# Edge stage of a two-layer graph transformer: one-hot comparisons that read lane and partition numbers from PSUM, with two banks for the edge sums

### What does this kernel compute?

```python
def gt_layer(x, ntype, etype, src, dst, Wk, Wq, Wv, Wa, Watt, Wmsg, pri, skip, g, b):
    ...
    kw = kT[src, :, etype]
    m = vT[src, :, etype]
    a = jnp.einsum('ehd,ehd->eh', kw, q[dst]) * pri[:, etype].T / SQRT_D
    att = edge_softmax(a, dst, n)
    msg = (m * att[:, :, None]).reshape(-1, H * HS)
    hag = jax.ops.segment_sum(msg, dst, num_segments=n)
    ...
h = x
for l in range(L):
    h = gt_layer(h, ...)
return _layernorm(x + h @ ff_w + ff_b)
```

### What was edited?

A bank of PSUM, `fixed_ps`, is filled once in each edge stage with `lane` (128 columns) and `part` (one column). `of_rank` comes from a comparison of two tensors, `local_b` in SBUF and `part` broadcast from PSUM, in place of the comparison of a tensor with a number for each partition. `to_rank` comes from the same comparison as before with `lane` read from PSUM as the first operand. The bank is taken from `sum_ps`, which has two; the semaphores and counts of the batches follow. Lines below L1108 move down by 4 to 8.

```diff
-        UB = 3
+        UB, SB = 3, 2
         batches = [(a, min(a + UB, CT)) for a in range(0, CT, UB)]
+        PER = len(batches) // SB
...
-        sum_ps = ps(st, "sum_ps", [P, 3, 512])
+        sum_ps = ps(st, "sum_ps", [P, SB, 512])
+        fixed_ps = ps(st, "fixed_ps", [P, 512])
+        lane_ps, part_ps = fixed_ps[:, 0:P], fixed_ps[:, P:P + 1]
...
             def spread_ranks(dve, c, b, i):
                 dve.wait_ge(s_loc[b], (i + 1) * 16)
                 for q in range(4):
-                    dve.tensor_scalar(of_rank[:, b, q * QT:(q + 1) * QT, :].rearrange("p t e -> p (t e)"),
-                                      local_b[:, b, q * QT * P:(q + 1) * QT * P], part[:], None, ALU.is_equal).then_inc(s_of[b], 1)
+                    dve.tensor_tensor(of_rank[:, b, q * QT:(q + 1) * QT, :].rearrange("p t e -> p (t e)"),
+                                      local_b[:, b, q * QT * P:(q + 1) * QT * P], part_ps.broadcast_to([P, QT * P]), ALU.is_equal
+                                      ).then_inc(s_of[b], 1)
...
-                dve.tensor_tensor(to_rank[:, b, q * QT:(q + 1) * QT], lane[:].unsqueeze(1).broadcast_to([P, QT, P]),
+                dve.tensor_tensor(to_rank[:, b, q * QT:(q + 1) * QT], lane_ps.unsqueeze(1).broadcast_to([P, QT, P]),
...
+                dve.tensor_copy(lane_ps, lane[:]).then_inc(s_fixed, 1)
+                dve.tensor_copy(part_ps, part[:]).then_inc(s_fixed, 1)
+                dve.wait_ge(s_fixed, 2)
...
-                            elif n % 3 == 2:
-                                act.wait_ge(s_sum[2], c + 1)
+                            elif n % SB == SB - 1:
+                                act.wait_ge(s_sum[SB - 1], c * (PER - 1) + n // SB + 1)
                             else:
-                                act.wait_ge(s_sum[n % 3], c * 2 + n // 3 + 1)
+                                act.wait_ge(s_sum[n % SB], c * PER + n // SB + 1)
...
-                            pe.wait_ge(s_sumc[n % 3], ONE + c * 2 + n // 3)
+                            pe.wait_ge(s_sumc[n % SB], ONE + c * PER + n // SB)
```

More of the change, by code:

```diff
@@ L1110, in program @@
         sums = sb(st, "sums", [P, 2, CT, REC])
-        UB = 3
+        UB, SB = 3, 2
         batches = [(a, min(a + UB, CT)) for a in range(0, CT, UB)]
+        PER = len(batches) // SB
+        assert len(batches) % SB == 0
         qe_ps = ps(st, "qe_ps", [P, CT * D])
         turn_ps = ps(st, "turn_ps", [P, 4, P])
-        sum_ps = ps(st, "sum_ps", [P, 3, 512])
+        sum_ps = ps(st, "sum_ps", [P, SB, 512])
+        fixed_ps = ps(st, "fixed_ps", [P, 512])
+        lane_ps, part_ps = fixed_ps[:, 0:P], fixed_ps[:, P:P + 1]
         with nc.Block() as block:
@@ L1121, in program @@
                  "exp", "prob", "pcol", "used", "ends", "endsd", "out", "go"))
-            s_win = sem("e_win")
+            s_win, s_fixed = sem("e_win"), sem("e_fixed")
             if not l:
@@ L1126, in program @@
             s_pv = [[sem(f"e_pv{b}{q}") for q in range(4)] for b in range(2)]
-            s_sum = [sem(f"e_sum{k}") for k in range(3)]
-            s_sumc = [sem(f"e_sumc{k}") for k in range(3)]
+            s_sum = [sem(f"e_sum{k}") for k in range(SB)]
+            s_sumc = [sem(f"e_sumc{k}") for k in range(SB)]
             fwd_d = start_d[0:EP].rearrange("(c t e) -> c t e", t=CT, e=P)
@@ L1278, in _ @@
                                 act.wait_ge(s_used[b], ONE + i + 1)
-                            elif n % 3 == 2:
-                                act.wait_ge(s_sum[2], c + 1)
-                            else:
-                                act.wait_ge(s_sum[n % 3], c * 2 + n // 3 + 1)
[L1283 to L1286, removed]
+                            elif n % SB == SB - 1:
+                                act.wait_ge(s_sum[SB - 1], c * (PER - 1) + n // SB + 1)
+                            else:
+                                act.wait_ge(s_sum[n % SB], c * PER + n // SB + 1)
+                            last = act.copy(sums[:, b, t0:t1, :], sum_ps[:, n % SB, 0:(t1 - t0) * REC].rearrange("p (t f) -> p t f", f=REC)
+                                            ).then_inc(s_sumc[n % SB], 1)
+                        for k in range(SB):
+                            act.wait_ge(s_sumc[k], ONE + c * PER + PER)
                         act.dma_start(out_d[ds(c, 1), :, :, :].rearrange("a j t f -> j (a t) f"), sums[:, b]).then_inc(s_out[b], 16)
@@ L1328, in _ @@
                             pe.wait_ge(s_pv[b][(t1 - 1) // QT], ONE + i + 1)
-                            pe.wait_ge(s_sumc[n % 3], ONE + c * 2 + n // 3)
+                            pe.wait_ge(s_sumc[n % SB], ONE + c * PER + n // SB)
                             for t in range(t0, t1):
-                                last = pe.matmul(sum_ps[:, n % 3, (t - t0) * REC:(t - t0 + 1) * REC], to_rank[:, b, t, :],
+                                last = pe.matmul(sum_ps[:, n % SB, (t - t0) * REC:(t - t0 + 1) * REC], to_rank[:, b, t, :],
                                                  pv[:, b, t, :], start=True, stop=True)
-                            last.then_inc(s_sum[n % 3] if n < len(batches) - 1 else s_used[b], 1)
+                            last.then_inc(s_sum[n % SB] if n < len(batches) - 1 else s_used[b], 1)
         st.close()
```

### Where does the old version spend its time?

How to read it: one execution, slowest core, us unless ns; L and a number is a source line. 1 busy time by engine, 2 the same in 40 slices (tenths; PEclk the granted TensorE clock), 3 DMA queues, 4 the chain that set the end, 5 groups by cost and what they waited for, 6 DMA issues and landing times. The chain is left out here.

```text
span 5930.1 us, 75994 instructions
## 1 busy us (share of the span) xinstructions
PE 3888.4 (66%) x19279; PEld 2908.1 (49%) x19280; DVE 3581.7 (60%) x6760; ACT 1663.9 (28%) x4125; POOL 3928.0 (66%) x3959
## 2 busy tenths in 40 slices
PE   2888856666666666665388876666666666666524
PEld 1322346665655655555233335555555555556414
DVE  3554556666666666665666656666666666666657
ACT  0444511111111111111366651222222222222226
POOL 4556467777777777776133337777777777777565
PEclk8888866667666676667688986667766776666656
DMA  7999866666666666666388976666667666666511
GB/s 127 385 355 369 361 197 190 186 183 188 188 187 184 185 184 189 185 183 170 101 360 357 378 294 175 185 186 189 187 185 187 185 191 186 185 185 188 153 40 34
DMA packets 413476, 1234.48 MB, mean 208 GB/s; under 512 B 169651, under 2 KB 222903, under 8 KB 362130
## 3 DMA queue, kind: packets, MB, share of 16 engines
q0 software_dynamic: 202768, 852.28, 44.2%
q1 hardware_dynamic: 121302, 144.14, 12.4%
q10 hardware_dynamic: 89044, 234.66, 10.6%
HBM read 576.49 MB, written 726.60 MB: 220 GB/s over the span
## 5 line engine op out<-in xcount | busy, mean ns | idle before, releaser
L1150 POOL DMA_INDIRECT kv_e_<-table_d,row_s_ x1568 | 1541.1, 983 | 485.1 <-issue 480.3
L1150 POOL DMA_INDIRECT kv_e<-table_d,row_s x1568 | 1536.7, 980 | 491.8 <-issue 486.0
L1331 PE MATMUL sum_ps<-pv,to_rank 128*128 128x136 f32 x3136 | 622.8, 384 | 149.7 <-DVE pv L1244 149.7
L1331 PE MATMUL sum_ps_<-pv_,to_rank_ 128*128 128x136 f32 x3136 | 614.7, 381 | 149.5 <-DVE pv_ L1244 149.5
L1331 PEld LDWEIGHTS sum_ps<-pv,to_rank 128*128 128x128 f32 x3136 | 603.6, 288 | 178.0 <-issue 178.0
L1331 PEld LDWEIGHTS sum_ps_<-pv_,to_rank_ 128*128 128x128 f32 x3136 | 595.5, 285 | 177.8 <-issue 177.8
L1297 PE MATMUL qe_ps<-q_w,of_rank 128*128 (+1 forms) x3168 | 536.6, 327 | 155.9 <-DVE kq L1223 122.7
L1297 PE MATMUL qe_ps_<-q_w_,of_rank_ 128*128 (+1 forms) x3168 | 530.6, 326 | 126.0 <-DVE kq_ L1223 100.4
L1223 DVE TENSOR_TENSOR kq<-kv_e,qe_ps 128x512 f32<-128x512 f32 x392 | 267.6, 683 | 523.0 <-DMA kv_e<-table_d,row_s 522.9
L1223 DVE TENSOR_TENSOR kq_<-kv_e_,qe_ps_ 128x512 f32<-128x512 f32 x392 | 267.8, 683 | 521.1 <-DMA kv_e_<-table_d,row_s_ 521.0
L1297 PEld LDWEIGHTS qe_ps<-q_w,of_rank 128*128 128x128 f32 x3168 | 469.9, 230 | 211.0 <-issue 180.2
(11 more groups left out here) (402 smaller groups left out, 6488.5 us busy)
## 6 DMA issues: line engine op xcount, KB each, us to landing
part_d<-sums ACTq DMA_DIRECT2D x105, 1088.0 KB, 4.8
part_d<-sums_ ACTq DMA_DIRECT2D x98, 1088.0 KB, 4.8
local_b<-local_d SPq DMA_DIRECT2D x100, 512.0 KB, 6.2
local_b_<-local_d SPq DMA_DIRECT2D x100, 512.0 KB, 5.6
kv_e<-table_d,row_s POOLq DMA_INDIRECT x1568, 2.8
kv_e_<-table_d,row_s_ POOLq DMA_INDIRECT x1568, 2.8
q_w<-q_d SPq DMA_DIRECT2D x100, 64.0 KB
q_w_<-q_d SPq DMA_DIRECT2D x100, 64.0 KB
```

The source lines that it names most:

```text
L1150: pool.indirect_dma_start(out=kv_e[:, b, t, :], out_offset=None, in_=table_d, in_offset=bass.IndirectOffsetOnAxis(ap=row_s[:, b, t:t + 1], ...
L1331: last = pe.matmul(sum_ps[:, n % 3, (t - t0) * REC:(t - t0 + 1) * REC], to_rank[:, b, t, :], pv[:, b, t, :], start=True, stop=True)
```

### How fast was the old version?

| | |
|---|---|
| median of 3 runs | 5927.63 us (5916.28 to 5936.7) |
| span of the profiled execution | 5930.1 us |
| profiled execution's own time | the page gives the span alone |
| POOL busy | 3928.0 us, 66% |
| TensorE busy, matmul | 3888.4 us, 66% |
| VectorE busy | 3581.7 us, 60% |
| ScalarE busy | 1663.9 us |
| DMA from the indirect queue | 44.2% of 16 engines |

### What did the forecast say?

The prediction took GpSimd's 3136 back-to-back gathers in the two edge stages as the bound. Its terms, -108.0 + 5 + 0.7 + 1.6 = -100.7 us, took 5927.6 to 5827 us, range 5808 to 5862.

### Did it help?

New time over old: 0.9822, so faster.

| | before | after |
|---|---|---|
| median, 4 runs each | 5926.66 us | 5826.27 us |
| lowest to highest | 5916.28 to 5936.7 | 5819.6 to 5836.84 |
| span of the profiled execution | 5930.1 us | 5817.8 us |
| POOL busy | 3928.0 us | 3815.5 us |
| VectorE busy | 3581.7 us | 3740.5 us |

The ratio is 0.9822, 95% interval 0.9807 to 0.9837, and the medians differ by 100.4 us.

What follows compares the result with a forecast made beforehand.

Steps and rivals of the forecast that it cites:

- Gathers, -108.0: GpSimd's gathers in both edge stages: comparisons with all operands in SBUF no longer lengthen them, 108.0 us less.
- The row at 1340.04: Timeline row before the change: a gather of 1.45 us beside two to_rank comparisons, read as to_rank lengthening gathers.
- the Trainium skill's inference: At GpSimd's gathers: a tensor_tensor leaves descriptor generation alone, so only of_rank's 52 us would be gained.
- L1238, +5: VectorE subtraction with both inputs in SBUF, once a chunk: still lengthens gathers, 5 us, a tenth of its upper bound.
- Tails, +1.6: After the last gather of both edge stages: the slower of_rank has no cover, 1.6 us more for two.
- first chunk, +0.7: First chunk, where POOL waits for pv: the slower of_rank is not covered, 0.7 us more.
- VectorE, 0 in the loop: Chunk loop: of_rank's extra 0.65 us a chunk stays hidden, with 4.9 us of slack left at gather 12.
- Two banks, 0: TensorE's edge sums with two PSUM banks, not three: waits of at most 0.8 us a chunk stay hidden, 0.
- A: Rival at the gathers: to_rank, still reading local_c from SBUF, keeps lengthening them by 55 us; 5882 us, 5%.
- B: Rival at gather 12: shorter chunks and later pv make POOL wait, half the gain gone; 5877 us, 4%.
- C: Rival on VectorE: PSUM comparisons run at a fraction of the rate and VectorE becomes the bound; 6085 us, 3%.
- D: Rival at the gathers: VectorE's SBUF writes or something coinciding lengthens them, so the change does nothing; 5928 us, 3%.

### Why was the prediction right?

**Gathers, -108.0.** The term was right in cause and size. POOL's busy time on them fell by 54.1 and 58.4, 112.5 us. The difference to 108.0 has two parts: the prediction measured the excess from the median of 947 ns, and the undisturbed gathers of before have a mean of 946.2, from which the excess is 110.4 us (52.9 beside of_rank, 57.5 beside to_rank); and undisturbed gathers were themselves 0.9 ns shorter in the run after, 2.8 us that the change is not shown to have brought. That both comparisons carry the term is shown by the two runs with one of them. The row at 1340.04 was the right thing to believe against the Trainium skill's inference. One reading was too wide: that all their operands lie in SBUF is common to L1199 and L1204, but to L1226 (score) as well, which lengthens nothing. The forecast didn't suffer, since the change takes away both forms that do.

**L1238, +5.** Mis-sized: 14 gathers over 0.97 us lie beside it, longer by 0.9 us in all, and a run without it gains nothing that can be measured. The row taken for the lower bound was no test: the 14 gathers all start 0.05 to 0.14 us after the subtraction does, and the gather at 1002.56 starts 0.34 us before it.

**Tails, +1.6, and first chunk, +0.7.** Too small. From the last gather to the last copy the stages take 23.2 and 23.1 us where they took 21.7 and 21.3, +3.3 us together; POOL's wait in the first chunk grew by 1.9. Put together with measured sizes, the first and the last gather of the stages come 111.2 us closer (the first chunk's wait and L1238 are in that) and the tails take 3.3 more: -107.9, where the sum said -100.7. The medians differ by 100.4 and the spans by 112.3, so the runs' scatter is wider than this error. That 5827 us stands beside a median of 5826.27 is partly luck; the terms themselves were off by 7 us.

**VectorE, 0 in the loop.** Right in its result, wrong in its reading. I took 4.9 us of slack from gather 12 alone. The ring pv, edge sums, to_rank, scores, maxima, of_rank, pv was not looked at, and it had by estimate 1.8 to 2.6 us left after the change; the run with four more reductions, which fits into 4.9, cost 65 us. The slack at gather 12 itself went the same way: from the end of the first pv to the gather's start it is 6.4 us before, at the median of each stage, and 4.4 and 4.2 after, a loss of 2.0 to 2.2 where the prediction had 0.65 + 0.55 = 1.2. The sign was in the page of before: to_rank waited 15.1 us for sum_ps in layer 1, and waits 108.1 us there now. The wait of kq for its gathers, the time that the ring has to spare in front of the data, fell from 522.9 us to 330.6:

```profile
DVE kq L1231 <- DMA kv_e<-table_d,row_s: 330.6, 189, 5.2
...
DVE to_rank L1209 <- PE sum_ps L1339: 108.1, 79, 2.8
```

**Two banks, 0.** Right: ratio 1.0003 without the rest of the change. The shortest sums got 0.4 us longer, within the 0.8 a chunk that the prediction allowed under cover.

**Range.** 5826 us lies well inside 5808 to 5862. The lower end is a small slip: 5826.9 - 5 - 1.6 - 10 is 5810.

**Rivals.** A (to_rank keeps disturbing gathers) fell with the gathers beside it, none over 0.97 us in the change. B (the gain turns into a wait at gather 12) didn't happen, but was nearer than 4.9 us suggested. C (a fraction of the rate) fell with 682 ns. D (coincidence or writes) fell with the run that moves only the second operand: it writes the same tile at the same place in the order as the change does, and 49 us of excess are back.

### What carries over to other kernels?

Where GpSimd issues gathers back to back, look for its long instructions and at what VectorE runs beside them: an operand stream in a free PSUM bank may take the disturbance away at the price of a slower instruction. Compare instructions that disturb with instructions that don't in the same trace, since their operand forms tell what the edit must reach, if all that don't disturb are looked at. When an edit lengthens work under cover, follow every ring that passes through it, and not only the wait that is nearest; a run with that work doubled measures the cover.

### What did the runs show that was not expected?

- A number for each partition read from PSUM leaves a tensor_scalar at 488 ns and its neighbours disturbed; the same number as a broadcast stream costs 682 ns and disturbs nothing.
- A comparison that reads one PSUM element for all 512 positions runs at 682 ns, and the product kq, which reads 512 of them, at 685.
- Between the end of the pv that it waited for and the gather's start lie about 0.8 us, so that much of a gap that is read from two timelines is not slack.
- Where in a gather the neighbour begins decides. In the run with of_rank on two SBUF streams, 108 gathers have it begin beside them later than 0.2 us after their own start, and none of them is over 0.96 us; all the lengthened ones meet it earlier. With the tensor_scalar of before, 15 gathers that met it 0.3 to 0.5 us after their start are lengthened too, to at most 1.07 us.
- POOL's waits for a semaphore are partly called issue in this profile, in the run with four reductions nearly all of them: of the new waits of the run with eight reductions in front, the view of the line puts 1145.7 - 965.4 = 180 us under issue and 239 under pv.
